# Output projection of a fused attention and feed-forward layer: another order of tiles, residual, transposes and weight loads

**Trace summary.** One profiled execution on the slowest core, in us unless ns is written; L12 is line 12 of the kernel. 1 busy time (PEld: TensorE's weight loads), 2 busy tenths in 40 slices (PEclk: granted clock), 3 DMA queues, 4 the chain that ended last, 5 costly groups with the idle time before them and its releaser, 6 DMA issues.

```text
span 2200.0 us, 30510 instructions; the slowest of 8 cores (2193.5 to 2200.0 us)
## 1 busy us (share of the span) xinstructions
PE 2141.2 (97%) x10184; PEld 977.9 (44%) x10184; DVE 1354.5 (62%) x2091; ACT 429.3 (20%) x634; POOL 226.6 (10%) x406
## 2 busy tenths in 40 slices
PE   5999999999999998999999999999999999999997
PEld 2444444444444443444444444444444444444443
DVE  4578786666666665767766767676766533333333
ACT  3323222222222220012222222222222100001001
POOL 0000000101010100000000000000000111111110
PEclk9999999999999999999999999999999999999998
DMA  9566545466666644223322223232323484456444
GB/s 265 96 119 121 92 77 96 81 112 104 107 103 109 112 80 134 77 80 106 108 95 100 96 99 106 89 108 87 108 87 108 161 279 151 154 189 226 154 151 153
DMA packets 85509, 268.44 MB, mean 122 GB/s; under 512 B 9328, under 2 KB 25712, under 8 KB 84080
## 3 DMA queue, kind: packets, MB, share of 16 engines
q0 software_dynamic: 57600, 209.74, 38.4%
q1 hardware_dynamic: 27760, 56.75, 7.8%
HBM read 255.97 MB, written 18.87 MB: 125 GB/s over the span
## 4 chain that ended last, share of the span: by engine, by line
PE 90%; DVE 4%; DMA 3%; issue 2%; ACT 0%; DVEq 0%; SPq 0%; ACTq 0%; POOLq 0%
PE psA L505 66%; PE psA L708 19%; PE psA L489 2%; DMA ut<-x_own 2%; PE psA L643 1%; DMA wb<-wf 1%; DVE ut L1200 0%; DMA xs<-x_pre_fm 0%; DVE xln_tm L1211 0%; DVE hj L938 0%; DVE xq L919 0%; DVE ut L1090 0%; PE psB L462 0%; DVE tB L998 0%; DVE bst L1202 0%
## 5 line engine op out<-in xcount | busy, mean ns | idle before, releaser
L505 PE MATMUL psA<-xl,fc 128*128 128x512 bf16 x2480 | 555.3, 379 | 0.0
L505 PE MATMUL psA<-xq,wc 128*128 128x512 bf16 x2440 | 547.2, 379 | 4.4 <-ACT tB L789 2.2
L505 PEld LDWEIGHTS psA<-xl,fc 128*128 128x128 bf16 x2480 | 242.7, 98 | 292.6
L505 PEld LDWEIGHTS psA<-xq,wc 128*128 128x128 bf16 x2440 | 238.4, 98 | 293.4 <-issue 6.7
L708 PE MATMUL psA<-wb,hh 128*128 128x512 bf16 x1648 | 360.6, 379 | 0.0
L708 PEld LDWEIGHTS psA<-wb,hh 128*128 128x128 bf16 x1648 | 161.2, 98 | 194.7 <-issue 0.5
L505 PE MATMUL psA<-xl,wb 128*128 128x512 bf16 x992 | 234.2, 379 | 1.3 <-DVE hs L1136 1.3
L505 PE MATMUL psA<-xq,wb 128*128 128x512 bf16 x976 | 230.4, 379 | 0.0
L1125 DVE TENSOR_SCALAR wb<-wb 128x2048 bf16<-128x2048 bf16 x103 | 71.2, 699 | 221.8 <-DMA wb<-wdn 214.7
L434 POOL DMA_DIRECT2D wb<-wgu x124 | 66.6, 541 | 812.2 <-PE psA L505 345.4
L505 PEld LDWEIGHTS psA<-xl,wb 128*128 128x128 bf16 x992 | 97.0, 98 | 118.6 <-issue 1.8
(11 more groups left out here) (97 smaller groups left out, 1608.2 us busy)
## 6 DMA issues: line engine op xcount, KB each, us to landing
wb<-wgu POOLq DMA_DIRECT2D x128, 512.0 KB, 3.8
wb<-wdn POOLq DMA_DIRECT2D x103, 512.0 KB, 3.6
wb<-wf POOLq DMA_DIRECT2D x32, 512.0 KB, 8.3
wb<-wzg POOLq DMA_DIRECT2D x32, 512.0 KB, 7.9
wb<-wz POOLq DMA_DIRECT2D x32, 512.0 KB, 7.9
wd<-wdn POOLq DMA_DIRECT2D x25, 512.0 KB, 3.5
xs<-x_pre_fm SPq DMA_DIRECT2D x16, 512.0 KB, 13.9
xs<-x_own_fm SPq DMA_DIRECT2D x16, 512.0 KB, 12.3
```

Source lines behind the costliest of these rows:

```text
L505: ins = t.matmul(psA[:, bank, :], w(k), x[:, k, :], start=(first and k == 0), stop=(k == 7), skip_group_check=True)
```

**Starting point.**

| what | value |
| --- | --- |
| measured, median of 3 | 2201.42 us (2200.73 to 2202.16) |
| profiled execution | 2201.57 us, its longest span 2200.0 us (core 7) |
| spans of cores 0 to 7 | 2193.8, 2198.4, 2197.6, 2193.7, 2198.0, 2193.5, 2195.3, 2200.0 us |
| mean granted TensorE clock | 0.993 to 0.995 of full speed |
| busy, core 7 | TensorE 97%, VectorE 62%, ScalarE 20%, GpSimd 10% |
| output projection, core 7 | 832.2 to 962.9 us of the span |

**Reference program.**

```python
# x: [4, 2048, 2048] float32; D = S = 2048, I = 8192
xn = rmsnorm(x) * rms_w
out_gate = silu(xn @ Wga.T) * (xn @ Wgb.T)
f = sigmoid(xn @ Wf.T + Wf_b)
z = (xn @ Wz.T) * sigmoid(xn @ Wzg.T)
h = linear_scan(f, z)                      # h = f*h + z along the tokens
y = (out_gate * h) @ Wout.T + Wout_b       # the output projection
x = layernorm(x + (y + x))                 # 2x + y: the residual is doubled
g = x @ ((gate_w - 128) * gate_scale).T
u = x @ ((up_w - 128) * up_scale).T
m = (silu(g) * u) @ ((down_w - 128) * down_scale).T
x = layernorm(x + m)
```

**Modification.** The first pass makes the four groups of tile 0 instead of six groups. The bank order changes with it. The residual of the next tile is doubled after a tile's normalisation instead of after its second group, `lower` comes after the fourth group, and the transposes of a tile come after the fourth group of the next tile instead of after its third. GpSimd issues the first four gate and up loads once tile 0 is normalised.

```diff
-BANK = (1, 3, 5, 0, 2, 4)
+BANK = (1, 3, 5, 4, 0, 2)
...
             g.wait_ge(s_cb, 5 * NQ)
             g.wait_ge(s_mm, mm(NQ - 1, "M4"))
+            g.wait_ge(s_ln, 1)
             for w, (b, s, h) in enumerate(FIRST[:4]):
                 g.dma_start(out=wb[fslot(w)][:], in_=d_gu[b, s]).then_inc(s_w[fslot(w)], 16)
...
-            for g in range(NB):
-                out_part(g // 4, g % 4, 0, 14)
+            for dc in range(4):
+                out_part(0, dc, 0, 14)
             t.wait_ge(s_wo2, 32)
             t.wait_ge(s_gt, 4 * KP)
-            for g in range(NB):
-                out_part(g // 4, g % 4, 14, KS)
+            for dc in range(4):
+                out_part(0, dc, 14, KS)
             for tt in range(1, NTT):
                 for dc in range(4):
-                    if tt > 1 or dc >= 2:
-                        out_part(tt, dc, 0, KS)
-                    if dc == 2:
-                        ln_tr(tt - 1)
+                    out_part(tt, dc, 0, KS)
+                ln_tr(tt - 1)
...
                     v.bn_stats(bst[:, i, dc, :], u[:, sl]).then_inc(s_bn, 1)
-                    if dc == 1 and tt + 1 < NTT:
-                        residual(tt + 1)
-                    if dc == 2 and tt >= 1:
-                        lower(tt - 1)
+                if tt >= 1:
+                    lower(tt - 1)
                 if tt in (5, 6):
                     take_off(2 * (tt - 5))
                     take_off(2 * (tt - 5) + 1)
                 ln_chain(tt, i, 4 * (tt + 1))
                 v.tensor_scalar(xln_tm[:, tt, :], u[:], agg[:, i, 0:1], lst[:, i, 2:3],
                                 ALU.subtract, ALU.mult).then_inc(s_ln, 1)
+                if tt + 1 < NTT:
+                    residual(tt + 1)
```

**Outcome.** Change in run time: -0.63%.

| | before | after |
| --- | --- | --- |
| measured, median of 6 runs | 2202.05 us | 2189.3 us |
| ratio after / before, 95% interval | | 0.9937 [0.9913, 0.9961] |
| profiled execution, longest span | 2200.0 us (core 7) | 2187.3 us (core 7) |
| shortest span | 2193.5 us | 2184.2 us |
| waits for normalised tokens, core 7 | 10.5 us, 2 times | 0.5 us, once |

The kernel is about 0.6% faster.

The account below looks back on a forecast made before the run. TensorE bounds the stretch, idle mainly awaiting normalised tokens. Core 7 was to lose 14.9 us, core 2 10.3 us to 2187.3, the slowest; with 1.6 us over the longest span, 2189.0 us, 8 in 10 between 2185.0 and 2193.0.

Parts of the forecast that it names:

- The sum: Whole kernel: core 7 loses 10.5 + 1.3 + about 3.1 = 14.9 us, core 2 10.3 us; time 2189.0 us.
- Tile 0 is complete late: Projection start: 84 multiplies over six groups complete tile 0 only after 832.2, part of the first wait, 7.9 us on core 7.
- forward by several us, and the wait is gone: First transposes, core 7: held-back weights land x_own several us before 848.8, removing the 2 us of wait otherwise left.
- the second wait: Core 7's smaller wait for normalised tokens, 2.6 us: goes because transposes one group later give 3.5 us.
- The restart: After a wait, transposes take 1.86 instead of 1.06 us and the next 14 multiplies 4.03 instead of about 3.2: 1.6 us more.
- The bank: First feed-forward product: its bank is freed three groups earlier in the new order, so the 1.3 us wait goes.
- The slowest core: Core 7 falls from 2200.0 to 2185.1 us, core 2 from 2197.6 to 2187.3 us and becomes the slowest.
- The other side: VectorE, doubling at each tile's end, falls behind; waits stay as long, time stays 2202 us; within 0.2%: 0.05.

**Why the prediction was right, and which of its steps were off.**

**The sum held.** The prediction was 2189.0 us; the kernel took 2189.3 us. It came to this from the waits of TensorE for the normalised tokens, a slow restart after each of them, and a 1.3 us wait for a bank. On core 7 all three are gone but for 0.45 us: the stretch from the first multiply of the projection to the first feed-forward product fell by 14.7 us, where 14.9 us had been summed. That the total met the forecast to 0.3 us is in part luck, as the account of the slowest core below shows.

**The main cause is that TensorE no longer waits for the first tile's tokens.** On six cores this wait was 7.3 us before, on core 7 7.9 and on core 1 8.3 us, and with the slow restart behind it, it made up most of the 9 to 11 us by which the projection became shorter on seven of the cores (126.1 to 128.2 us before, 116.8 to 117.0 after); core 7 was also rid of a wait of 2.6 us and a restart at a later tile (130.6 to 117.4 us). No single part of the change carries it. With the late transposes alone, added to the kernel before, the 7.28 us became 3.82 us: one group, 3.5 us. With the whole change but six groups in the first pass again, 1.62 us were left on all cores: 2.2 us less, the length of one doubling. Completing tile 0 first took the last 1.6 us. The held-back loads add nothing where the residual lands early, but without them four cores waited 2.6 to 2.7 us and the kernel took 2193.4 us.

One part of the race was left as it was. Of the 13.3 us that VectorE needs for the first tile in the kernel after, it stands 1.68 us for ScalarE, which has been idle for 30.92 us and now loads a table before the square root of this tile (core 7 after):

```profile
855.48 1.28 ACT L816 ACT_TABLE_LOAD   x1 [30.92 <-DVE lst L1097]
...
857.08 0.16 DVE L1099 RECIPROCAL lst<-lst 128x1 f32<-128x1 f32 x1 [1.68 <-ACT lst L816]
```

At tile 6 of the kernel before the same step waits 0.40 us. Loading the table while the residual is still on its way was not tried.

**"Tile 0 is complete late" was true but sized by the wrong limit.** The prediction took the landing of the residual, at 848.8 us on core 7, as what VectorE starts from, and the 13.3 us from there to the tokens came out (846.3 + 13.3 = 859.6 us, and the transposes start at 859.7). That limit holds for cores 7 and 1. The other six had 7.27 to 7.29 us although the residual landed 14.1 to 16.0 us after the start: there the first group, complete some 18.7 us after the start, set the moment. That the early completion of tile 0 is the main thing fell all the same: undone alone it costs 1.6 us of wait per core.

**That the held-back loads bring the landing "forward by several us, and the wait is gone", was too much.** Holding the loads back brought core 7's landing forward by 1.8 us (16.6 to 14.8 us after the start), the mean of the cores by 1.9 us, and core 7 still waited 0.45 us. Over all kernels, five with the loads held and three with them early, it is 2 to 3 us. The Trainium skill, "DMA: Bandwidth & Descriptors", section "Issuing engines are not separate DMA queues", says that transfers issued by different engines share the same 16 DMA engines and interleave; the trace agrees, as GpSimd's loads delay SyncE's residual tile. But they are not all that fills those engines: without them SyncE's own transfers do, as the last section shows.

**That the second wait goes because "one group later is 3.5 us, above its 2.6 us", named too little.** In the kernel before VectorE on core 7 stood 5.67 us in the middle of a tile for the next residual tile, ahead of that wait of 2.6 us:

```profile
946.61 2.29 DVE L1090 SCALAR_TENSOR_TENSOR ut<-ut,bc 128x2048 f32<-128x2048 f32 x1 [5.67 <-DMA ut<-x_own]
...
957.04 1.87 PE L594 MATMUL psB<-idb,xln_tm 128*128 128x128 bf16 x16 [2.62 <-DVE xln_tm L1211]
```

With the transposes late and the doubling still inside the tile, a second wait of 0.3 to 1.5 us stayed on seven cores; with everything else changed and only the doubling put back, transposes waited up to 3.2 us at tile 6 and up to 1.5 us at tile 7. It is the doubling's place between tiles that ends these waits: the residual tile has landed by then, and VectorE doubles it without standing.

**The restart.** Forecast as 1.6 us per wait, it was 1.8 to 2.5 us on the cores with little else to wait for (core 2: the projection took 126.5 - 116.8 = 9.7 us less for a wait of 7.3); on core 7, with two waits, both restarts together came to some 3.2 us, where 3.1 us had been forecast. The windows of core 7 before show it (stretch, its length, busy time of PE, PEld, DVE, ACT and POOL, granted clock, DMA share, GB/s):

```profile
856.00:860.00 4.00, 0.52 (x3) 0.02 (x1) 3.58 (x7) 0.00 (x0) 0.00 (x0) 1.00 0.00 0
860.00:864.00 4.00, 0.00 (x0) 0.00 (x0) 1.89 (x6) 1.49 (x2) 0.00 (x0) 0.62 0.00 0
864.00:866.00 2.00, 1.59 (x16) 1.62 (x17) 1.90 (x4) 0.00 (x0) 0.00 (x0) 0.50 0.38 66
866.00:870.00 4.00, 4.00 (x18) 1.72 (x17) 0.94 (x2) 1.02 (x1) 0.00 (x0) 0.78 0.57 233
```

TensorE stood idle, the granted clock fell to 0.50 of 2.4 GHz, its lower level of 1.2 GHz, and came back after work had resumed. In the kernel after it is 1.00 from 856 to 872 us. The Trainium skill, "TensorE: Matmul & The Clock Gate", section "What's actually happening", gives the same two levels and says that an idle TensorE is put back to the lower one; the trace agrees.

**The bank.** The 1.3 us wait at the first feed-forward product went with the new order and returned with the old one, on every core. The prediction's reason for it was off: the 40 groups go through six banks in turn, and the bank of the first feed-forward product was that of the last group in the old order and is that of the sixth from the end in the new one, so it is freed five groups earlier and not three. In the time the wait is not seen: with the old banks the kernel took 2188.85 us, and the down product 1.2 us less in the mean of the cores (443.6 against 444.8 us). Why it did stays open.

**The slowest core was forecast wrongly.** Core 7 was to end at 2185.1 us and core 2, at 2187.3 us, to be the slowest. Core 7 ended at 2187.3 us and core 2 at 2185.5. Core 7 gave back 2.6 us in the down product (443.6 to 446.2 us), where it waited 0.6 and 1.2 us in the first 61 us and 1.9 us at the end, instead of 1.5 us at the end alone, and core 2 began its projection 1.5 us earlier. The two misses cancel, and that the slowest span came out as forecast, 2187.3 us, is luck. Why the down product varies was not tried. In the same run cores 5 and 6 began it up to 0.8 us before core 7 and took 443.6 and 443.5 us, so it is not simply a consequence of the earlier finish of the projection.

**The other side did not come.** VectorE carries the doubling between tiles and does not fall behind: after the first tile of the kernel after no transposes wait on any core.

**What to carry to other kernels.**

Write a wait as a race between two sums: when the waiter asks, and when the work is ready, each from the same starting point. Here landing + 13.3 us (15.6 with the doubling on the way) against 27.8 us (24.3 one group earlier) gives most of the first waits to 0.1 us, unless another limit, the completion of the first group, comes later, or TensorE was itself held for a bank before it asked. Read every core before taking the slowest one's limit for all: six equal waits of 7.3 us beside unequal landings say that the landing is not what ends them. And work that needs a transfer belongs where the transfer has long ended, not where its buffer happens to be free.

**What the runs showed of the hardware that was not expected.**

A short wait costs its length, a slightly longer one up to nearly twice that. Waits of 1.6 us, with the first pass over six groups, left the transposes at 1.05 us and the projection 1.7 us longer; waits of 2.64 and 2.67 us on cores 1 and 5 of the kernel with early loads cost 2.8 us and 5.1 us of the projection (119.6 and 121.9 us against 116.8; 0.4 us of the second is a wait for a bank). On core 5 TensorE was at work again from 865.09 us, and its windows show the clock going down only after that (the first number behind the comma is the busy time of TensorE, the third from the end the granted clock):

```profile
864.50:865.00 0.50, 0.00 (x0) 0.00 (x0) 0.50 (x2) 0.00 (x0) 0.00 (x0) 1.00 0.00 0
865.10:865.50 0.40, 0.40 (x8) 0.40 (x9) 0.40 (x1) 0.00 (x0) 0.00 (x0) 1.00 0.00 0
865.50:866.00 0.50, 0.50 (x10) 0.50 (x8) 0.50 (x1) 0.00 (x0) 0.00 (x0) 0.66 0.24 33
866.00:868.00 2.00, 2.00 (x10) 0.90 (x8) 1.83 (x2) 1.02 (x1) 0.00 (x0) 0.50 0.92 266
868.00:869.00 1.00, 1.00 (x4) 0.43 (x3) 0.90 (x3) 0.00 (x0) 0.00 (x0) 0.50 1.02 434
869.00:870.00 1.00, 1.00 (x6) 0.39 (x4) 0.90 (x2) 0.00 (x0) 0.00 (x0) 0.96 0.16 66
```

On core 1 of the same run the granted clock stays at 1.00 from 860 to 872 us. So equal idle times may or may not be followed by a slow stretch: of the four cores that waited 2.64 to 2.67 us, two had one.

While the residual tiles are on their way, the DMA engines are as busy without the four loads as with them. From 836 to 844 us core 7's DMA share was 1.05 to 1.09 before and 1.03 to 1.04 after, while what they moved fell from 321 and 427 GB/s to 259 and 289 GB/s. What kept them busy is in the queues of these 8 us (packets, MB, share of the 16 engines; software_dynamic is GpSimd's queue, hardware_dynamic SyncE's), before and after:

```profile
q0 software_dynamic: 572, 2.06, 78.7%
q1 hardware_dynamic: 117, 0.93, 28.4%
```

```profile
q1 hardware_dynamic: 293, 2.17, 102.4%
q0 software_dynamic: 9, 0.02, 1.3%
```

Before, GpSimd's loads took most of the engines' time; after, SyncE's own transfers (the bias row copied to all partitions, and two residual tiles) filled it alone. That fits a landing that came only 1.8 us earlier on core 7 with 2 MB held back.
